# The step from a distance layer to the last adjacency product, done by halves of the rows

### Which function is being tuned?

```python
def _L2_gnn_ref(z, dist_matrix, W, B, mu, sigma):      # the distance layer
    h = z @ W + B
    mask = (dist_matrix < CUTOFF) & ~jnp.eye(N, dtype=bool)
    r = jnp.where(mask, dist_matrix, 1.0)
    sens = jnp.exp(-(1.0 / r - 1.0 / mu[0]) ** 2 / (2.0 * sigma[0] ** 2))
    S = jnp.where(mask, sens, 0.0)
    return S @ h

def _L3_gnn_ref(input, adj, weight, bias):             # the last layer
    h = input @ weight
    out = jnp.maximum(adj @ h + bias, 0.0)
    return _graph_pool(out, adj)        # max over the neighbours of each row

x = _layernorm(x + _L0_gnn_ref(x, adj, adj, ...))
x = _layernorm(x + _L1_gnn_ref(x, adj, ...))
x = _layernorm(x + _L2_gnn_ref(x, adj, L2_gnn_W, L2_gnn_B, L2_gnn_mu, L2_gnn_sigma))
x = _layernorm(x + _L3_gnn_ref(x, adj, L3_gnn_weight, L3_gnn_bias))
```

### What was edited?

In the distance layer, the first half's output, which is complete after step 3, is turned on TensorE in step 4, added on VectorE in step 5 (with its mean and variance), given its square root on ScalarE and normalised on VectorE ahead of step 7, and turned again on TensorE in step 7, all through banks 0 to 3. After the layer come the first half's features (same banks) and the turning of the second half; then the last product starts. The second half's rows are turned after the third buffer of its first step (`x_second`), their features made after the first buffer of its second step (`v_second`). The queue of loads no longer waits for all four buffers before the last product's first loads; the candidates `cand2` load behind these four instead of ahead of them.

```diff
@@ -399,6 +401,7 @@
                 for b in range(NBUF):
                     sp.wait_ge(a_out[b], u0)
                     load_A(b, blk(0, 0, b), 0)
+                sp.dma_start(cand2.rearrange("p t n -> p (t n)"), cand_d).then_inc(cand_in, 16)
                 with sp.Fori(1, 2 * ITERS) as n:
                     h = sp.snap(n // ITERS)
                     first = sp.snap((n * 8 + h * 16) % NT, max_val=NT - 8)
@@ -534,9 +537,6 @@
                     load_made(b, n)
 
 
-            for b in range(NBUF):
-                sp.wait_ge(a_out[b], USES_L3)
-            sp.dma_start(cand2.rearrange("p t n -> p (t n)"), cand_d).then_inc(cand_in, 16)
             last_loads(USES_L3)
 
             one_v = onehot_d.rearrange("(k j h p) n -> p k j h n", k=SLOTS, j=NT, h=2)
@@ -948,16 +948,59 @@
                                         stop=n % ITERS == ITERS - 1 and i == 7)
                     if all(m // 2 != b for m in order[i + 1:]):
                         ins.then_inc(a_out[b], 1)
-            pe.wait_ge(ot_ready, 10)
+                    if n == ITERS and i == 3:
+                        for g in range(4):
+                            pe.wait_ge(acc_free, 32 + g + 1)
+                            for k in range(4):
+                                t = 4 * g + k
+                                last = pe.transpose(bank(g)[:, k * P:(k + 1) * P], OT[:, t * P:(t + 1) * P], ident[:, :])
+                            last.then_inc(h_full, 1)
+                    if n == 2 * ITERS - 1 and i == 3:
+                        pe.wait_ge(v_dve, 2 + 1)
+                        pe.wait_ge(h_free, 4)
+                        for g in range(4):
+                            for k in range(4):
+                                last = pe.transpose(bank(g)[:, k * P:(k + 1) * P], X[:, 4 * g + k, :], ident[:, :])
+                            last.then_inc(h_full, 1)
+            pe.wait_ge(h_free, 8)
+            for g in range(4):
+                for k in range(4):
+                    t = 4 * g + k
+                    last = pe.matmul(bank(g)[:, k * P:(k + 1) * P], OT[:, t * P:(t + 1) * P], Wt[:, 3, :],
+                                     start=True, stop=True)
+                last.then_inc(h_full, 1)
+            pe.wait_ge(acc_free, 40)
             drain()
-            transposes(lambda t: OT[:, t * P:(t + 1) * P])
-            drain()
-
-
-            transposes(lambda t: X[:, t, :], norm=4)
-            drain()
-            pe.wait_ge(ot_ready, 11)
-            features(lambda t: OT[:, t * P:(t + 1) * P], Wt[:, 3, :])
+            for g in range(4, 8):
+                m = misc()
+                for k in range(4):
+                    t = 4 * g + k
+                    last = pe.transpose(m[:, k * P:(k + 1) * P], OT[:, t * P:(t + 1) * P], ident[:, :])
+                last.then_inc(ms_full, 1)
+
+            def x_second():
+
+                drain()
+                for g in range(4, 8):
+                    if g % 2 == 0:
+                        pe.wait_ge(v_dve, 2 + g // 2)
+                    else:
+                        pe.wait_ge(v_act, 6 + g // 2 - 1)
+                    m = misc()
+                    for k in range(4):
+                        last = pe.transpose(m[:, k * P:(k + 1) * P], X[:, 4 * g + k, :], ident[:, :])
+                    last.then_inc(ms_full, 1)
+
+            def v_second():
+
+                drain()
+                for g in range(4, 8):
+                    m = misc()
+                    for k in range(4):
+                        t = 4 * g + k
+                        last = pe.matmul(m[:, k * P:(k + 1) * P], OT[:, t * P:(t + 1) * P], Wt[:, 3, :],
+                                         start=True, stop=True)
+                    last.then_inc(ms_full, 1)
 
             def group(g):
 
@@ -985,12 +1028,11 @@
                         last = pe.transpose(bank(4 * h + i)[:, k * P:(k + 1) * P], OT[:, t * P:(t + 1) * P], ident[:, :])
                     last.then_inc(rows_turned, 1)
 
-            pe.wait_ge(acc_free, 40)
-            l3_from = ms.n - 8
+            pe.wait_ge(h_free, 12)
             for u in range(2 * ITERS):
                 h = u // ITERS
-                if u < 4:
-                    pe.wait_ge(ms_free, l3_from + 2 * u + 2)
+                if u == 2:
+                    drain()
                 for b in range(NBUF):
                     pe.wait_ge(a_in[b], 16 * (USES_L3 + A_L1[b] + u + 1))
                     for m in range(8):
@@ -1000,6 +1042,10 @@
                                         start=u % ITERS == 0 and b == 0 and jj == 0,
                                         stop=u % ITERS == ITERS - 1 and b == NBUF - 1 and jj == 1)
                     ins.then_inc(a_out[b], 1)
+                    if (u, b) == (0, 2):
+                        x_second()
+                    if (u, b) == (1, 0):
+                        v_second()
                     if (u, b) == (ITERS, 1):
                         turned_rows(0)
                     if (u, b) == (ITERS + 2, 0):
@@ -1375,6 +1421,12 @@
                     at = h * HALF + k * BANK
                     act.activation(OT[:, at:at + BANK], bank(4 * h + k), ACT.Copy).then_inc(acc_free, 1)
 
+            def r_root(h):
+
+                act.wait_ge(v_var, 2 + h + 1)
+                r = rstd[:, 0, 16 * h:16 * h + 16]
+                act.activation(r, r, ACT.Sqrt).then_inc(v_std, 1)
+
             for n in range(2 * ITERS):
                 for k in range(3):
                     guess(k, n, 1)
@@ -1384,20 +1436,33 @@
                 if n < 2 * ITERS - 1:
                     for k in range(3):
                         guess(k, n + 1, 0)
-                if n % ITERS == ITERS - 1:
-                    half_out(n // ITERS)
-            act.wait_ge(acc_free, 40)
-            act.sem_inc(ot_ready, 8)
-            ms.n += 8
-            normalise(4, X, X)
-
-
-            for g in range(8):
+                if n == ITERS - 1:
+                    half_out(0)
+                if n == 2 * ITERS - 2:
+                    r_root(0)
+            for g in range(4):
+                act.wait_ge(h_full, 5 + g)
+                act.activation(OT[:, g * BANK:(g + 1) * BANK], bank(g), ACT.Copy).then_inc(h_free, 1)
+            half_out(1)
+            for g in range(4):
+                act.wait_ge(h_full, 9 + g)
+                act.activation(V[:, 4 * g:4 * g + 4, :], bank(g).rearrange("p (t c) -> p t c", c=P), ACT.Copy)\
+                    .then_inc(h_free, 1)
+            r_root(1)
+            act.wait_ge(v_mean, 2 + 2)
+            for g in (5, 7):
+                for t in range(4 * g, 4 * g + 4):
+                    ins = act.activation(X[:, t, :], X[:, t, :], ACT.Identity, scale=rstd[:, 0, t:t + 1],
+                                         bias=st6[:, 0, t, 0:1])
+                ins.then_inc(v_act, 1)
+            ms.n += 4
+            for g in range(4, 8):
                 m = misc()
                 act.activation(OT[:, g * BANK:(g + 1) * BANK], m, ACT.Copy).then_inc(ms_free, 1)
-            act.wait_ge(ms_free, ms.n)
-            act.sem_inc(ot_ready, 1)
-            to_v(V[:, :, :])
+            for g in range(4, 8):
+                m = misc()
+                act.activation(V[:, 4 * g:4 * g + 4, :], m.rearrange("p (t c) -> p t c", c=P), ACT.Copy)\
+                    .then_inc(ms_free, 1)
             for h in range(2):
                 act.wait_ge(a_out[NBUF - 1], USES_L3 + ITERS * (h + 1))
                 for k in range(4):
@@ -1418,7 +1483,7 @@
                     act.activation(OP[:, e, 16 * h:16 * h + 16, :],
                                    (rows_h if e == 0 else rest_h).rearrange("p (t c) -> p t c", c=P), ACT.Copy)\
                         .then_inc(part_a, 1)
-            normalise(5, X, X)
+            normalise(4, X, X)
 
         @block.vector
         def _(dve):
@@ -1891,6 +1956,30 @@
                 dve.scalar_tensor_tensor(out=u, in0=T[:, (3 * n + k) % 2, :], scalar=2.0, in1=u,
                                          op0=ALU.subtract, op1=ALU.mult).then_inc(n_made, 1)
 
+            def r_spread(h):
+
+                tt = slice(16 * h, 16 * h + 16)
+                for t in range(16 * h, 16 * h + 16):
+                    last = did(dve.bn_stats(st6[:, 0, t, :], X[:, t, :]))
+                after(last)
+                for t in range(16 * h, 16 * h + 16):
+                    last = did(dve.bn_aggr(mv[:, 0, t, :], st6[:, 0, t, :]))
+                after(last)
+                dve.tensor_scalar(rstd[:, 0, tt], mv[:, 0, tt, 1], EPS, None, ALU.add).then_inc(v_var, 1)
+
+            def r_scales(h):
+
+                tt = slice(16 * h, 16 * h + 16)
+                dve.wait_ge(v_std, 2 + h + 1)
+                after(did(dve.reciprocal(rstd[:, 0, tt], rstd[:, 0, tt])))
+                dve.scalar_tensor_tensor(out=st6[:, 0, tt, 0], in0=mv[:, 0, tt, 0], scalar=-1.0,
+                                         in1=rstd[:, 0, tt], op0=ALU.mult, op1=ALU.mult).then_inc(v_mean, 1)
+
```

(38 more changed lines are left out.)

### What does the profiler show before the change?

One profiled execution on the slowest core, in us unless ns is written; L12 is line 12 of the kernel. 1 busy time (PEld: TensorE's weight loads), 2 busy tenths in 40 slices (PEclk: granted clock), 3 DMA queues, 4 the chain that ended last, 5 costly groups with the idle time before them and its releaser, 6 DMA issues.

```text
span 2572.5 us, 23698 instructions
## 1 busy us (share of the span) xinstructions
PE 2394.8 (93%) x7824; PEld 1138.0 (44%) x7889; DVE 1957.8 (76%) x3390; ACT 1000.0 (39%) x1094; POOL 305.3 (12%) x397
## 2 busy tenths in 40 slices
PE   8999999999999999989999996599979999999993
PEld 5444444444444444534444443443435444333442
DVE  5787686767676677579999997776767753899987
ACT  5575765655655555640000003888861011000001
POOL 3000000000000000000000000000000005775240
PEclk9999999999999999899999997899989999999997
DMA  9989898989899888624343422066765787544521
GB/s 360 353 304 347 304 350 307 355 311 336 326 335 345 336 320 337 238 99 156 139 163 131 162 100 115 34 252 272 290 247 216 307 311 255 151 125 129 148 64 33
DMA packets 117075, 608.67 MB, mean 237 GB/s; under 512 B 11040, under 2 KB 15936, under 8 KB 62304
## 3 DMA queue, kind: packets, MB, share of 16 engines
q1 hardware_dynamic: 92016, 513.89, 54.0%
q0 software_dynamic: 19040, 51.31, 6.4%
q10 hardware_dynamic: 5904, 42.01, 4.0%
HBM read 522.95 MB, written 84.21 MB: 236 GB/s over the span
## 4 chain that ended last, share of the span: by engine, by line
PE 66%; DVE 13%; ACT 11%; issue 6%; DMA 2%; POOL 1%; ACTq 0%; SPq 0%; DVEq 0%; POOLq 0%
PE PS L762 29%; PE PS L904 17%; PE PS L998 9%; PE PS L975 5%; DVE OT L2007 4%; PE PS L743 2%; ACT R L1344 2%; DVE R L1884 2%; DVE R L1891 1%; PE PS L733 1%; ACT R L1366 1%; DVE st L1607 1%; POOL V L676 1%; DVE R L1508 1%; DVE R L1518 1%
## 5 line engine op out<-in xcount | busy, mean ns | idle before, releaser
L762 PE MATMUL PS<-A,V 128*128 128x512 f32 x1024 | 490.4, 602 | 1.7
L762 PE MATMUL PS<-A,R 128*128 128x512 f32 x1024 | 490.0, 601 | 1.8 <-issue 0.2
L904 PE MATMUL PS<-R 128*128 128x512 f32 x1024 | 441.1, 592 | 0.0
L975 PE MATMUL PS<-A,R 128*128 128x512 fp8e4 x1536 | 340.2, 382 | 22.4 <-DVE OT L2007 20.8
L1774 DVE SCALAR_TENSOR_TENSOR R<-R,Mt 128x1024 f32<-128x1024 f32 x256 | 322.8, 1280 | 18.1 <-PE PS L904 17.5
L2007 DVE TENSOR_TENSOR OT<-OT,PS 128x2048 f32<-128x2048 f32 x126 | 287.9, 2285 | 33.2 <-PE PS L975 31.0
L904 PEld LDWEIGHTS PS<-R 128*128 128x128 f32 x1024 | 194.3, 190 | 240.2 <-issue 237.8
L1039 ACT ACTIVATE R<-PS,cols 128x512 bf16<-128x512 f32 x256 | 173.2, 677 | 327.1 <-PE PS L733 278.6
L1500 DVE TENSOR_SCALAR R<-R 128x512 bf16<-128x512 bf16 x256 | 74.2, 292 | 279.5 <-ACT R L1039 279.1
L762 PEld LDWEIGHTS PS<-A,R 128*128 128x128 f32 x1024 | 185.6, 191 | 168.9 <-issue 165.6
L762 PEld LDWEIGHTS PS<-A,V 128*128 128x128 f32 x1024 | 185.5, 191 | 168.5 <-issue 165.2
(11 more groups left out here) (262 smaller groups left out, 2659.1 us busy)
## 6 DMA issues: line engine op xcount, KB each, us to landing
A<-in_adjT SPq DMA_DIRECT2D x200, 2048.0 KB, 8.7
onehot_d<-R POOLq DMA_DIRECT2D x128, 256.0 KB, 7.0
A<-s_d SPq DMA_DIRECT2D x16, 2048.0 KB, 14.3
A<-onehot_d SPq DMA_DIRECT2D x32, 1024.0 KB, 6.8
s_d<-R ACTq DMA_DIRECT2D x16, 1024.0 KB, 6.9
s_d<-OT ACTq DMA_DIRECT2D x16, 1024.0 KB, 7.5
s_d<-X ACTq DMA_DIRECT2D x8, 1024.0 KB, 9.9
A<-in_adjT SPq DMA_DIRECT2D x8, 1024.0 KB, 5.2
```

Source lines behind the costliest of these rows:

```text
L762: ins = pe.matmul(bank(k), v[:, blk(h, it, b ^ swapped(p)) + jj, :], A[b][:, jj * HALF + k * BANK:jj * HALF + (k + 1) * BANK], start=it == ...
L904: last = pe.matmul(agg_bank(q, k, e), Y[:, k, s, :], QA[:, n % 4, e * BANK:(e + 1) * BANK], start=s == 0, stop=s == NT - 1)
L975: last = pe.matmul(bank(4 * (g % 2) + i), OP[:, e, j, :], hot[:, k, j % HOTS, i * BANK:(i + 1) * BANK], start=e == 0, stop=e == 2)
```

### How fast was the old version?

| | |
|---|---|
| median of 3 runs | 2566.54 us (2565.52 to 2573.94) |
| the profiled execution | 2574.12 us, span 2572.5 us |
| TensorE (PE) busy | 2394.8 us, 93% of the span |
| VectorE (DVE) busy | 1957.8 us, 76% |
| ScalarE (ACT) busy | 1000.0 us, 39% |
| chain that ended last | PE 66%, DVE 13%, ACT 11%, issue 6% |

### Did it help?

The kernel now needs 1.1% less time.

| | before | after |
|---|---|---|
| median | 2570.24 us (4 runs, 2565.52 to 2574.68) | 2543.7 us (4 runs, 2541.84 to 2544.49) |
| span of the profiled execution | 2572.5 us | 2541.9 us |
| TensorE busy | 2394.8 us | 2382.6 us |

The ratio is 0.9893 (95% interval 0.9879 to 0.9908): 1.1% faster, or 24 to 31 us. The forecast was 2548 us in a range of 2541 to 2560. Runs of one kernel lie up to 9 us apart.

What follows compares the result with a forecast made beforehand. It took the step-by-step seam between distance layer and last product, with TensorE idle 17.4 us, as the bound. Start 26 us earlier, 7.6 us back inside the product: -26 + 7.6 = -18 us, giving 2548 us, range 2541 to 2560.

Steps and rivals of the forecast that it cites:

- the first term: Between distance layer and last product: TensorE's 17.4 us of idle time in the stretch 1902 to 1955 is removed.
- a chain of short steps on three engines: Between distance layer and last product: 38.4 us of turning, adding, normalising and turning again in sequence, 17.4 us of TensorE idle.
- The moved work's price: TensorE work moved into layer and product: 16 transposes about 3 us, half's features 4.6 us.
- Cost inside the distance layer: Layer ends 5 us later: two times 16 transposes, about 3 us each; root and normalised tiles delay last weights about 3 us.
- Length of the step between the layers after the change: Behind the distance layer stand 4.6 us of features and 3 us of transposes; last product starts near 1915, not 1941.
- inside the product again: Inside the last product the second half costs TensorE 3 + 4.6 us; its normalisation ends before its transposes are due.
- The loads: The last product's first adjacency blocks load during the last step of the distance layer; no size given.
- VectorE's lists (the sorting of candidates) as the limit behind: Lists start only some 2 us earlier, but VectorE's 18.2 us wait afterwards lets TensorE come 18 us sooner, barely.
- The way in which it might have got slower: Lists start late behind four blocks and second-half rows, distance layer's loop slips well over 5 us: about 2575 us, chance 0.03.

### Why was the prediction right, and where its sum was off?

The main cause: TensorE, which is busy nearly without a break in the layer before and in the product after, no longer stands still between them. From the distance layer's last matmul to the last product's first one it took 38.4 us before and takes 5.3 us after; of this 2.8 us come back in the distance layer and 5.3 us inside the product, so the kernel gains 25.0 us there by the two traces. The measured ratio, 0.9893 (0.9879 to 0.9908), is 24 to 31 us.

These 25.0 us can be added up from the rows. 17.4 us are TensorE's idle time between the layers. 6.9 us are the same transposes and features at the high clock: they took 21.0 us of TensorE between the layers and take 14.1 us in their new places. The last 0.7 us is that the two sets of transposes inside the distance layer (3.5 us) make it only 2.8 us longer. The forecast had the first term and not the second.

The time of 2543.7 us lies near the low end of the forecast range, 2541 to 2560 us, and that it lies inside it is in part luck. The range was counted from 2566.5 us for the kernel before, which then measured 2570.2 us over four runs. In relation to its base the range allows a gain of at most 25.5 us, and the measured ratio on the same base of 2566.5 us would be 2539 us. The mechanism was right, and the gain was forecast at 18 us where it is 25 us.

- **What bound the step between the two layers was a chain of short steps on three engines, not TensorE's work: right.** TensorE was idle for 17.4 of the 53 us around it, 12.1 of them in one wait for normalised rows. With only the second half's rows handled there again, that wait came back at 7.8 us and the step was 21.3 us long (kernel 2556.3 us); with only the first half's, the wait was 10.8 us and the step 22.4 (kernel 2559.4 us). The two halves are worth 10.6 and 14.3 us by these traces, together 24.9, which is all of the gain (12.6 and 15.7 by the medians, where the whole is 26.5).
- **The moved work's price: the step that failed, in its size.** The prediction put 16 transposes at about 3 us and the half's features at 4.6 us, the features as half of the 9.25 us that all of them took between the layers, the transposes without a row (there the first 16 took 3.54 us, the next 16 only 1.83). In their new places they take 1.75 and 3.57 us. Most of the old rows stood in stretches in which the granted clock was 0.54 to 0.66 (at 0.99 to 1.00 only the second 16 transposes and the last of the features), while the new places follow TensorE work without a wait and run at 1.00. For four sets of 16 transposes and two halves of the features that is 4 x 1.25 + 2 x 1.03 = about 7 us of TensorE work priced too high, the size of the difference between the forecast of -18 us and the -25.0 us of the traces. The prediction named the mean clock of 0.81 around the step and gave it no price.
- **Cost inside the distance layer: 5 us forecast, 2.8 measured.** Two sets of transposes are 3.5 us there instead of 6. The square root with its table (1.28 + 0.22 us on ScalarE) and the 16 normalised tiles (4.19 us on VectorE) add nothing on top: with all of the first half's work taken out of the layer, the layer became just 2.8 us shorter, less than the transposes alone.
- **Length of the step between the layers after the change, 7.6 us forecast, 5.3 measured; inside the product again 7.6 forecast, 5.3 measured:** the same error, both times.
- **The loads: right in sign, with no price given.** The prediction said that the first blocks load during the layer's last step. Such early loads are needed only since the step between the layers is short: in the kernel before all loads had landed 9 us ahead of the product. With the loads held back until the layer's end, behind the candidates, TensorE waited 7.9 us for its first block and lost another 1.9 us at a clock of 0.53; the kernel took 2551.9 us instead of 2543.7. This is no third part beside the two halves: it shows only once the step is shorter than the loads.
- **VectorE's lists (the sorting of candidates) as the limit behind: right that they allow it, with two errors that cancel.** The forecast had the lists start some 2 us earlier than before, and with the 18.2 us that VectorE waited for TensorE afterwards that would have let TensorE come 20 us sooner, not the 25.0 that it does. They start 15.3 us behind the distance layer (1901.88 to 1917.21) where it was 25.0 before, 6.9 us earlier counted from the layer's first matmul, and the counts that TensorE needs in step 6 of the product are ready 6 us ahead of it, where it was 24 us before. VectorE's own wait for TensorE after them, 18.2 us before, is gone. The way in which it might have got slower, late lists and a distance layer that slips, did not come about. But VectorE's work behind the lists, which the pooling needs, would now come no sooner with a faster TensorE, and beyond these 6 us TensorE itself would meet the counts. That is read from the two traces; no run tested it.
- **What the low clock cost where it stood.** When TensorE's waits in the kernel before were filled with matmuls that nobody reads, the clock stayed at 1.00 and the step between the layers took 35.2 us instead of 38.4, the kernel 0.9988 (0.9979 to 0.9997) of its time. So about 3.3 us are to be had from the clock with the waits for other engines left in place, about half of the 6.9 us that the moved work gains from it. Most of the gain is the waits themselves.

Between the distance layer and the product 16 transposes took 3.55 us at a granted clock of 0.54, and 1.75 us at 1.00 in the changed kernel, a factor of two. The Trainium skill, page "TensorE: Matmul & The Clock Gate", section "Part 1: The HAM clock gate (the "warmup" mystery)", gives this gate two states, 1.2 GHz and 2.4 GHz, and reports that none between them was measured. The factor of two here agrees.

Not all settled: 3.4 us of the two profiled spans' difference arise ahead of the distance layer and 2.2 us behind the last product, where both kernels do the same work. Over six traces, of kernels with and without the change, these parts spread by 5.6 and 2.7 us. 2.4 us of the 3.4 and 1.7 us of the 2.2 stand behind two waits that are equally long in both traces (2.4 and 2.9 us): behind them the granted clock was 0.50 and 0.66 in the kernel before and 1.00 in the changed kernel. Why the clock fell in one trace and not in the other stays open, and so does the rest, 1.5 us.

### What carries over to other kernels?

Where one engine bounds the stages on both sides of a row-wise step (add, normalise, turn), split the rows in two: the first half's step goes into the layer that still makes the second half, and the second half's step into the product that first eats the first half. Price the moved work by a row of the same kind in a stretch at full clock, not by the row in the gap that is to be removed: behind waits it can be twice too long. Look at the granted clock of the very stretch a price is taken from. Then ask which loads and which side work (here the first 2 MB block, and the lists of VectorE) the shorter gap needs sooner, since each of them can become the next wait.

### What did the runs show of the hardware that was not expected?

- After an idle time of only 2.2 us (1902.46 to 1904.65 in the kernel before) TensorE's next 3.6 us ran at a granted clock of 0.54, near the lower level of 1.2 GHz. After 7.8, 7.9 and 10.8 us without work the next 3.6 to 3.7 us ran at 0.51 to 0.53. Behind all of these the clock was at 0.99 or 1.00 again, with small tiles as with large ones.
- A short wait is not always followed by the low clock. The same wait of 2.4 us in an earlier layer was followed by a low clock in three of six traces (0.50 in the kernel before) and not in the other three, and the same wait of 2.9 us in the pooling by 0.65 to 0.68 in the same three traces and 1.00 in the others. There 36 matmul records took 9.65 or 7.96 us.
- One such wait costs more than its length: with the loads held back TensorE idled for 7.9 us and needed 1.9 us more for the 48 records behind it.
- Between the two layers the loads ran at 414 to 427 GB/s, so 2 MB take, as an estimate, about 5 us. With the loads held back the first block, queued behind the candidates (2 MB each), landed 12.6 us after its own issue.
